# A graph kernel whose two gather stages get their fourth one-hot from ScalarE

**Profile.** One profiled execution on the slowest core, in us unless ns is written; L12 is line 12 of the kernel. 1 busy time (PEld: TensorE's weight loads), 2 busy tenths in 40 slices (PEclk: granted clock), 3 DMA queues, 4 the chain that ended last, 5 costly groups with the idle time before them and its releaser, 6 DMA issues. The chain is left out here.

```text
span 14433.6 us, 337836 instructions
## 1 busy us (share of the span) xinstructions
PE 10095.4 (70%) x82777; PEld 8680.3 (60%) x83480; DVE 9611.0 (67%) x39568; ACT 4328.9 (30%) x8019; POOL 6260.4 (43%) x6544
## 2 busy tenths in 40 slices
PE   2511555555555553999999999688888888887884
PEld 1311444444444442888888888577777766666663
DVE  7998666666666663555555555455599975559998
ACT  1300333333333331555555555544400002220000
POOL 0211777777777775222222222000067740007774
PEclk9755666666666666999999999899999999999997
DMA  4340333333333332333333333266667777763335
GB/s 143 100 145 14 61 61 61 61 61 61 61 61 61 61 61 38 104 105 105 104 105 105 105 105 104 84 193 191 191 197 205 204 143 91 91 91 99 103 103 89
DMA packets 1900253, 1490.55 MB, mean 103 GB/s; under 512 B 593919, under 2 KB 1704191, under 8 KB 1900023
## 3 DMA queue, kind: packets, MB, share of 16 engines
q1 hardware_dynamic: 1530231, 768.12, 21.3%
q0 software_dynamic: 313472, 683.21, 20.6%
q10 hardware_dynamic: 56448, 37.89, 0.8%
HBM read 866.89 MB, written 621.66 MB: 103 GB/s over the span
## 5 line engine op out<-in xcount | busy, mean ns | idle before, releaser
L719 POOL DMA_INDIRECT rec<-edge_dr,ixr x3328 | 3157.9, 949 | 1322.1 <-issue 882.3
L1100 POOL DMA_INDIRECT big_a<-row_dr,wix x960 | 907.6, 945 | 2465.9 <-PE ps_e L1223 1886.8
L823 PE MATMUL ps<-ident_b,hot_d 128*128 128x128 bf16 x3328 | 449.5, 279 | 2075.6 <-DVE dup L769 2071.3
L798 ACT ACTIVATE turned<-ps 128x1024 bf16<-128x1024 bf16 x832 | 851.2, 1023 | 2970.0 <-PE ps L825 2836.0
L1567 POOL DMA_INDIRECT big_a<-hop_dr,j_wix x960 | 952.2, 992 | 1558.7 <-issue 1407.6
L823 PEld LDWEIGHTS ps<-ident_b,hot_d 128*128 128x128 bf16 x3328 | 253.7, 120 | 2274.4 <-DVE dup L769 2208.5
L1567 POOL DMA_INDIRECT big_a<-hop_dr,g_wix x960 | 921.1, 959 | 1498.4 <-DVE g_wix L1574 1160.8
L840 PE MATMUL ps<-big_a,turned 128*128 x9984 | 1406.0, 294 | 0.0
L1629 PE MATMUL g_ps<-big_a,g_hot 128*128 128x128 f32 x7680 | 1105.1, 288 | 170.6 <-DVE g_hot L1588 99.1
L1631 PE MATMUL j_ps<-j_hot,big_a 128*65 128x128 f32 x7680 | 1037.8, 279 | 254.0 <-DVE j_hot L1588 158.3
L1588 DVE TENSOR_SCALAR j_hot<-iota_n,f_rel,f_w 128x128 f32<-128x128 f32 x3840 | 1153.4, 371 | 16.9 <-PE j_ps L1631 15.9
(11 more groups left out here) (334 smaller groups left out, 22631.2 us busy)
## 6 DMA issues: line engine op xcount, KB each, us to landing
row_dr<-rows SPq DMA_DIRECT2D x832, 260.0 KB
hop_dr<-big_a SPq DMA_DIRECT2D x832, 256.0 KB, 2.3
hop_dr<-big_a SPq DMA_DIRECT2D x832, 130.0 KB, 10.4
big_a<-p_dr SPq DMA_DIRECT2D x960, 96.0 KB, 1.9
ring<-in_edges SPq DMA_DIRECT2D x202, 320.0 KB, 3.4
rec<-edge_dr,ixr POOLq DMA_INDIRECT x3328
edge_dr<-ring SPq DMA_DIRECT2D x101, 320.0 KB, 3.7
big_a<-row_dr,wix POOLq DMA_INDIRECT x960
```

The source lines that it names most:

```text
L719: pool.indirect_dma_start(rec[:, r, t, :], None, edge_dr, bass.IndirectOffsetOnAxis(ap=ixr[:, r, t:t + 1], axis=0)).then_inc(s_rec[r], 16)
L798: act.activation(turned_sb[:, r % 2, :, :], turned_ps[r % 2], ACT.Copy).then_inc(s_cp, 1)
L823: pe.transpose(turned_ps[u][:, 0, t * P:(t + 1) * P], hot[:, u, t, :], ident_b[:, :])
L1100: pool.indirect_dma_start(gat[:, r, :, :].rearrange("p t w -> p (t w)"), None, row_dr, bass.IndirectOffsetOnAxis(ap=wix[:, r:r + 1], axis= ...
```

**Timings so far.**

- time, median of 3 runs: 14401.7 us
- the profiled execution: its own time, its span: 14435.17 us, 14433.6 us
- PE, DVE, ACT, POOL busy over the span: 70%, 67%, 30%, 43%
- stage g: first and last start of a one-hot (L1588): 10512.1 us, 11763.0 us
- stage j: first and last start of a one-hot (L1588): 13010.8 us, 14273.7 us
- 10700 to 11300 us (in g): PE, DVE, ACT, POOL busy: 537.60, 589.23, 0.00, 446.84 us of 600
- 13200 to 14000 us (in j): PE, DVE, ACT, POOL busy: 667.60, 783.73, 0.00, 611.49 us of 800
- granted TensorE clock in both stretches: 1.00

**Reference program.**

```python
def _spmm(row, col, val, v, n):
    return jax.ops.segment_sum(val[:, None] * v[col], row, num_segments=n)
...
for hop in range(NHOP):
    W, b, fc, bf = params[hop]
    h = x @ W
    agg, deg = (h, ones)
    for _ in range(hop + 1):
        agg = _spmm(row, col, edge_attr, agg, n)
        deg = _spmm(row, col, edge_attr, deg, n)
    safe_deg = jnp.where(deg > 0, deg, 1.0)
    y = jnp.where(deg > 0, agg / safe_deg, 0.0)
    y = y + b
    outs.append(_adaptive_enc(y, fc, bf))
```

**Change tried.** In both gather stages VectorE makes three of a group's four one-hots. ScalarE makes the fourth in three passes: the distance of node number and column, Abs(rel - n); one minus that, above 0, Relu(1 - distance); and that times the weight. The passes of neighbouring groups are interleaved: the distance for group k+2, then the equality for k+1, then the weight for k. The two intermediate tiles have two buffers each. ScalarE's loop has a body of 4 groups, those of the other engines 16. TensorE waits for both counts ahead of a group.

```diff
--- before.py
+++ after.py
@@ -1548,6 +1548,10 @@
                 wix = sb(name + "_wix", [P, RING, RING], i32, stack=st)
                 gat = from_tail(0, AHEAD * R * width).rearrange("p (k t w) -> p k t w", k=AHEAD, t=R)
                 hot = sb(name + "_hot", [P, RING, R, P], stack=st)
+                off = sb(name + "_off", [P, 2, P], stack=st)
+                is_ = sb(name + "_is", [P, 2, P], stack=st)
+                one = sb(name + "_one", [P, 1], stack=st)
+                s_one, s_off, s_is, s_last = sem(name + "_one"), sem(name + "_distances"), sem(name + "_equal"), sem(name + "_last_hots")
                 ps = st.enter_context(nc.psum_tensor(name + "_ps", [P, 8, 512], f32))
                 s_wix, s_hot, s_ag, s_add, s_zero, s_turn = (sem(name + "_windows"), sem(name + "_hots"), sem(name + "_sums"), sem(name + "_added"),
                                                              sem(name + "_zeroed"), sem(name + "_turn"))
@@ -1575,6 +1579,7 @@
 
                     for slot in range(RING):
                         window(slot, slot)
+                    v.memset(one[:, :], 1.0).then_inc(s_one, 1)
                     v.memset(into, 0.0).then_inc(s_zero, 1)
                     if by_rows:
                         v.wait_ge(s_zero, 1)
@@ -1584,7 +1589,7 @@
 
                     def weights(k, r):
                         wait(v, s_ag, k - RING + 1)
-                        for t in range(R):
+                        for t in range(R - 1):
                             v.tensor_scalar(hot[:, r % RING, t, :], iota_n[:, :], f_rel[:, bass.ds(k, 1), t], f_w[:, bass.ds(k, 1), t],
                                             ALU.is_equal, ALU.mult).then_inc(s_hot, 1)
 
@@ -1613,6 +1618,39 @@
                     for k in range(BACK):
                         add(GF - BACK + k, k - BACK, blocks[k])
 
+
+                @block.scalar
+                def _(act):
+                    act.wait_ge(s_one, 1)
+
+                    def distance(k, r):
+                        wait(act, s_is, k - 1)
+                        act.activation(off[:, r % 2, :], iota_n[:, :], ACT.Abs, bias=f_rel[:, bass.ds(k, 1), R - 1], scale=-1.0).then_inc(s_off, 1)
+
+                    def equal(k, r):
+                        act.wait_ge(s_off, k + 1)
+                        wait(act, s_last, k - 1)
+                        act.activation(is_[:, r % 2, :], off[:, r % 2, :], ACT.Relu, bias=one[:, 0:1], scale=-1.0).then_inc(s_is, 1)
+
+                    def weight(k, r):
+                        act.wait_ge(s_is, k + 1)
+                        wait(act, s_ag, k - RING + 1)
+                        act.activation(hot[:, r % RING, R - 1, :], is_[:, r % 2, :], ACT.Copy, scale=f_w[:, bass.ds(k, 1), R - 1]).then_inc(s_last, 1)
+
+                    def chunk(i):
+                        last = isinstance(i, int) and i > 0
+                        for r in range(RING):
+                            k = i * RING + r
+                            if not (last and r >= RING - 2):
+                                distance(k + 2, r + 2)
+                            if not (last and r == RING - 1):
+                                equal(k + 1, r + 1)
+                            weight(k, r)
+                    distance(0, 0)
+                    distance(1, 1)
+                    equal(0, 0)
+                    looped_to_last(act, GF // RING, chunk)
+
                 @block.tensor
                 def _(pe):
                     pe.wait_ge(s_zero, 2 if by_rows else 1)
@@ -1621,7 +1659,8 @@
                         for r in range(LONG):
                             k = i * LONG + r
                             pe.wait_ge(s_gat[r % AHEAD], i * (LONG // AHEAD * 16) + (r // AHEAD + 1) * 16)
-                            pe.wait_ge(s_hot, k * R + R)
+                            pe.wait_ge(s_hot, k * (R - 1) + R - 1)
+                            pe.wait_ge(s_last, k + 1)
                             wait(pe, s_add, k - 7)
                             for t in range(R):
                                 rows = gat[:, r % AHEAD, t, :]
```

**After the run.** New time over old: 0.997, so close to no change.

The kernel after takes 14357.64 us (median of 8 runs, 14352.16 to 14361.89) beside 14399.15 us before (8 runs, 14396.39 to 14403.06): a ratio of 0.997 with a 95% interval of 0.9961 to 0.998, 41.5 us less.

The account below looks back on a forecast made before the run. VectorE was taken to bound stages g and j, with GpSimd's gathers (about 1.25 us a group) right behind. Gains of about 30 us in g and 25 us in j, 55 us off 14402 us, gave 14347 us, range 14300 to 14425 us.

Parts of the forecast that it names:

- VectorE held the stages before, with GpSimd right behind it: Stages g and j: VectorE, busy nearly throughout, sets 1.30 and 1.32 us a group; one one-hot less leaves it about 1.0 us.
- GpSimd's floor of about 1.25 us a group: Stages g and j: gather plus issue ahead of it, 1200 us a stage, today's stages only 50 to 60 us above.
- TensorE needs 1.15 us a group: Stage g: 8 x 0.144 = 1.15 us of TensorE a group, less in j, so GpSimd needs more.
- ScalarE's three passes fit, at 0.95 to 1.15 us a group: Stages g and j: three 128x128 passes on idle ScalarE, with loop edges and waits, stay under GpSimd's pace.
- g falls to 960 x 1.265 us and some 6 us of start and end: Stage g: 1214 us plus some 6 us, a gain of about 30 us.
- j falls to 960 x 1.28 us and 6 us: Stage j: gathers shorten a little with VectorE less busy; 1229 us plus 6 us, a gain of about 25 us.
- The other side: Stages g and j: unhidden ScalarE waits or table reloads make 1.4 us a group, about 14575 us; slower by over 0.2%: 0.16.

**Why the prediction was right, and where it was off.**

The forecast was 14347 us, 55 us under the kernel before, for this reason: VectorE holds the two gather stages, GpSimd's gathers stand right behind it, and so a quarter less work for VectorE gives little. Measured were 14357.64 us, 41.5 us under it. The main cause of this small gain is GpSimd: it needs 1.25 to 1.28 us for each group's gather, and the kernel was at 1.28 to 1.30 us a group before the change. With half of the gathers left out, the kernel after took 13911.43 us and the kernel before 14366.74 us, so the change is worth 455 us without the full set of gathers and 42 us with it. It is GpSimd's work on a gather and not the transfer: with VectorE making two one-hots, GpSimd made 799 gathers in 1000 us of g at 210 GB/s and 801 in 1000 us of j at 106 GB/s.

- **VectorE held the stages before, with GpSimd right behind it.** Right for g. With half of the gathers gone and four one-hots on VectorE, a group of g still took 1.277 us, against 1.282 us with all of them. In j GpSimd stood beside VectorE and not behind it: neither had idle time to spare (0.0 us ahead of the one-hots, 0.306 us ahead of a gather, where 0.305 us is the least), and each slowed the other. With half of the gathers j went from 1.295 to 1.282 us a group; with one one-hot less on VectorE and all gathers, to 1.263 us.
- **GpSimd's floor of about 1.25 us a group, read from a stage where nothing else holds it.** Right. After the change a group of stage g takes 1.255 us, 0.951 us of gather and 0.305 us ahead of it. With VectorE making two one-hots in place of three, it was 1.252 us.
- **TensorE needs 1.15 us a group.** Too much: this was its busy time divided by the groups, at a pace that others set. With half of the gathers a group took 1.043 us with all eight matmuls. It had no effect on the sum, since GpSimd's pace is above either number.
- **ScalarE's three passes fit, at 0.95 to 1.15 us a group.** Right. A pass takes 0.386 to 0.402 us in the stages, ScalarE was busy for 801.13 of 1000 us over 797 groups of g (1.01 us a group), and with half of the gathers it kept up at 1.043 us a group. The Trainium skill, "ScalarE: Activation LUTs", What ACT_TABLE_LOAD costs, gives 186 ns and 0.833 ns an element, and about 93 ns more for each pointer operand; by that one pass over 128 elements with one pointer is an estimated 0.386 us. The trace agrees, with 0.386 us for the pass with the pointer to one, 0.390 and 0.401 us for the others. The Trainium skill, "ScalarE: Activation LUTs", Table sets: the hidden batching unit, says that the cheap functions, abs, relu and copy among them, are in every table set. The trace agrees: ScalarE loads no table in g or j, and its middle pass, between the other two functions, has 0.0 us of idle time ahead of it over 796 groups.
- **g falls to 960 x 1.265 us and some 6 us of start and end.** The pace was a little better than that, 1.255 us, but the 6 us for start and end is the term that was mis-sized. The stage took 1231.7 us, 27 us more than 960 x 1.255. The last 100 us of the stage go at 1.6 to 1.9 us a group, with the DMA engines 96 to 100% busy at 156 to 158 GB/s. It was so before too (1255.7 us, 25 us more than 960 x 1.282), so that part of the stage could gain nothing from the change. I had divided the whole stage by 960 and taken all of the difference to GpSimd's floor for gain. Forecast were some 30 us in g, measured 24.0 us.
- **j falls to 960 x 1.28 us and 6 us, because its gathers get shorter once VectorE is less busy.** The pace is right (1.277 us), and so is its reason: the mean gather of j went from 0.992 to 0.973 us, and to 0.946 us with VectorE making two one-hots and ScalarE idle. The end of the stage was missed here as well: the stage took 1252.2 us, 26 us and not 6 us more than 960 x 1.277. From the first to the last product j gained 14.8 us where 25 were forecast (by the forecast's own terms, from 1263 to 1235 us, it was 28). Some 10 us of what j lacks come from TensorE waiting for and reading ScalarE's one-hot: j took 1239.3 us where ScalarE made it and nobody read it, against 1249.5 us in the kernel after. I had no term for that. The two forecast stages are 2455 us together and measured 2484: the ends cost 41 us more than was put in, and the paces, a little better than forecast, hid 12 us of it by luck.
- **The other side, ScalarE at 1.4 us a group and 14575 us.** It did not come about; in g ScalarE was idle for 190.7 of 1000 us ahead of its last pass alone.

**What to carry to other kernels.**

Before work is moved off the busiest engine, read the pace of the next one from a stage where nothing holds it, here 1.25 us a gather on GpSimd against a group of 1.28 to 1.30 us: the difference, times the groups, is the most that can be won. Take the pace from the middle of a stage and look at its ends by themselves, since they may be held by something else (here by the transfers), and the mean over the whole stage then promises more than there is. To see what a change would be worth without its new limit, halve the work of the limit in both kernels and compare the two. And two engines that look full may be slowing each other: then taking work off either speeds up the other, as in j.

**What the runs showed of the hardware.**

An indirect gather on GpSimd isn't of a fixed length, although GpSimd does the same thing each time. In stage j its mean was 0.992 us beside four one-hots a group on VectorE, 0.971 to 0.973 us beside three and a fourth of ScalarE's that is read, 0.959 to 0.960 us beside three, and 0.946 us beside two; in g it was 0.957 us beside four and 0.947 to 0.951 us in all others with the full number of gathers. It works the other way too: in j VectorE's one-hot took 0.372 us on average beside all gathers and 0.343 us beside half of them. The Trainium skill, "DMA: Bandwidth & Descriptors", SWDGE vs HWDGE vs iDMA, says that GpSimd writes its descriptors into memory that VectorE locks it out of in a two-port mode. The trend in j agrees with that; that the one-hots run in such a mode no run here shows, nor why g hardly has it.

The end of each stage was slow with all gathers, at 156 to 159 GB/s with the DMA engines 89 to 101% busy in g, and not slow at all with half of them. The untouched stage i took 1167 us in one trace and 1211 to 1216 us in all others, a difference as large as what the change moved.
